# Attention's heads one step later, in pairs on TensorE, with five buffers of turned probabilities

### What is the reference?

```python
h = tokens(x)                                  # patches @ W + b + positions, and a class token in front
# attention, on layernorm(h)
q, k, v = split(n @ w_attn + b_attn)
a  = merge(softmax(q k^T) v)                   # within each image, 37 keys
a1 = merge(softmax(q mk^T) mv)                 # against 100 memory slots, shared by all images
alpha = sigmoid(concat(a, a1) @ w_alpha + b_alpha)
h = h + (alpha * a + (1 - alpha) * a1) @ w_proj + b_proj
# feed-forward, on n2 = layernorm(h): two of 8 experts for each token, 192 -> 768 -> 192
top2 = top_k(softmax(n2 @ gate_w + gate_b), 2), shares made to sum to 1
y = sum over top2 of share * (gelu(n2 @ w1[e] + b1[e]) @ w2[e] + b2[e])
h = h + y + bk_scale * (clip(green_features(n2 @ v_w)) @ out_w + out_b)
```

### What was edited?

Heads are computed five steps behind the scores instead of four; for the last five units they stay one step behind their own transposition, where they were. In even steps the heads stand at the end of TensorE's step, in odd steps at its start, so that the heads of two steps are neighbours. From step 23 on, they stand where they stood. `PTs` has five buffers, not three. Since a tile's stages are counted from its last unit's heads, the stages of tiles 0, 1 and 2 all come one step later on every engine; those of tiles 3 and 4 keep their steps. The code of ScalarE, VectorE and GpSimd is otherwise untouched.

```diff
-        NPT = 3
+        NPT = 5
         PTs = sb("PTs", [P, NPT, 512])
...
-        LAG_PROBS, LAG_HEADS = 3, 4
+        LAG_PROBS, LAG_HEADS = 3, 5
         PROBS = [i + LAG_PROBS for i in range(NU)]
         HEADS = [i + LAG_HEADS for i in range(NU)]
         PROBS[-1] = PROBS[-2]
-        HEADS[-1] = HEADS[-2]
+        for k in range(1, 6):
+            HEADS[-k] = PROBS[-k] + 1
+
+        def heads_first(i):
+            return i % 2 == 1 and i < NU
...
+            def heads_of(i):
+                for j in range(NU):
+                    if i == HEADS[j]:
+                        heads(j)
+
             for i in range(STEPS):
+                if heads_first(i):
+                    heads_of(i)
                 if i < NU:
                     scores(i)
                 for j in range(NU):
                     if i == PROBS[j]:
                         transposes(j)
-                for j in range(NU):
-                    if i == HEADS[j]:
-                        heads(j)
+                if i >= NU:
+                    heads_of(i)
                 for t in range(T):
                     if i == BLEND[t]:
                         blend(t)
...
                     if i == RANK[t]:
                         rank(t)
+                if i < NU and not heads_first(i):
+                    heads_of(i)
```

### Where does the old version spend its time?

The page is one execution under the profiler, slowest core; times in us unless marked ns, Lnnn a source line. Parts: engine busy times, 40 slices in busy tenths (PEclk is TensorE's granted clock), DMA queues, the critical chain, the costliest instruction groups (busy, mean ns, idle before and its releaser), DMA issues.

```text
span 215.0 us, 4716 instructions
## 1 busy us (share of the span) xinstructions
PE 192.9 (90%) x1558; PEld 164.5 (77%) x1558; DVE 108.3 (50%) x433; ACT 81.3 (38%) x275; POOL 91.4 (42%) x113
## 2 busy tenths in 40 slices
PE   7998798799987988878759799999999999999993
PEld 5896585456765856657544489999999999999982
DVE  5006275845445486565757046777777823100143
ACT  2007435698575774675120332322222222322100
POOL 8973000375583765876374003222223322435200
PEclk9999699999999999999958999999999999999999
DMA  6980015599999930101124885678778777651232
GB/s 174 394 191 22 0 34 143 79 225 221 192 166 336 422 124 18 40 0 40 37 68 96 226 231 160 149 163 172 154 175 189 169 161 152 152 130 18 26 98 85
DMA packets 18441, 30.28 MB, mean 141 GB/s; under 512 B 1703, under 2 KB 14969, under 8 KB 17906
## 3 DMA queue, kind: packets, MB, share of 16 engines
q1 hardware_dynamic: 15650, 27.57, 48.9%
q0 software_dynamic: 2768, 2.41, 8.0%
HBM read 22.03 MB, written 7.93 MB: 139 GB/s over the span
## 4 chain that ended last, share of the span: by engine, by line
PE 68%; DVE 10%; issue 7%; ACT 6%; POOL 4%; DMA 2%; SPq 1%; DVEq 0%; ACTq 0%; POOLq 0%
PE ps L1302 15%; PE ps L1289 11%; PE ps L1290 11%; PE ps L1187 4%; PE ps L1042 3%; ACT Eb L655 3%; PE ps L1122 3%; PE ps L1170 3%; POOL Eb L544 2%; PE ps L1032 2%; DVE mx L807 2%; PE ps L1094 2%; PE ps L1141 2%; PE ps L1095 2%; PE ps L1278 2%
## 5 line engine op out<-in xcount | busy, mean ns | idle before, releaser
L597 POOL DMA_INDIRECT sums<-mid,slot_row x15 | 23.6, 1572 | 59.5 <-DVE mid L978 46.4
L1289 PE MATMUL ps<-XT,early 128*128 128x128 f32 x204 | 39.6, 276 | 0.6 <-ACT XT L733 0.6
L1290 PE MATMUL ps<-XT,early 128*128 128x128 f32 x204 | 39.4, 275 | 0.0
L739 ACT ACTIVATE mid<-ps 128x384 f32<-128x384 f32 x34 | 16.7, 491 | 57.7 <-PE ps L1290 57.7
L1302 PE MATMUL ps<-early,mid 128*128 x204 | 36.0, 326 | 0.0
L544 POOL TENSOR_TENSOR Eb<-Eb,rs 128x400 f32<-128x400 f32 (+2 forms) x23 | 20.2, 879 | 37.0 <-DVE rs L834 36.8
L1302 PEld LDWEIGHTS ps<-early,mid 128*128 128x128 f32 x204 | 32.8, 190 | 0.0
L1289 PEld LDWEIGHTS ps<-XT,early 128*128 128x128 f32 x204 | 31.0, 192 | 1.0 <-issue 1.0
L1290 PEld LDWEIGHTS ps<-XT,early 128*128 128x128 f32 x204 | 31.0, 192 | 0.0
L978 DVE TENSOR_SCALAR mid<-ps,mid 128x192 f32<-128x192 f32 x17 | 7.1, 418 | 31.6 <-PE ps L1302 28.7
L655 ACT ACTIVATE Eb<-ps,mx 128x100 f32<-128x100 f32 (+1 forms) x60 | 19.8, 344 | 5.9 <-DVE mx L807 3.0
(11 more groups left out here) (192 smaller groups left out, 349.0 us busy)
## 6 DMA issues: line engine op xcount, KB each, us to landing
early<-in_w SPq DMA_DIRECT2D x17, 576.0 KB
early<-in_w SPq DMA_DIRECT2D x4, 1152.0 KB, 17.0
slots_in<-zero SPq DMA_DIRECT2D x1, 3977.0 KB, 24.4
pT<-in_patches SPq DMA_DIRECT2D x6, 392.0 KB, 6.9
mid<-slots_in SPq DMA_DIRECT2D x17, 97.0 KB, 3.5
vrep<-values SPq DMA_DIRECT2D x2, 384.0 KB
wsb<-in_weights SPq DMA_DIRECT2D x1, 720.0 KB
wsb<-in_weights SPq DMA_DIRECT2D x1, 438.8 KB
```

Of the source, the lines that this page charges most:

```text
L597: pool.indirect_dma_start(out=sums, out_offset=bass.IndirectOffsetOnAxis(ap=slot_row[:, b:b + 1], axis=0), in_=ysb[:, b % 3, :], in_offset ...
L739: act.activation(hT[:, b % 2, 3 * n:3 * n + 3, :], ps[:, 2 * (b % 2) + n, 0:3 * P].rearrange("p (f m) -> p f m", f=3), ACT.Gelu_apprx_tanh ...
L1289: pe.matmul(o, W1[:, w, 0, P * f:P * f + P], XT[:, b % 2, 0, :], start=True, stop=False)
L1290: ins = pe.matmul(o, W1[:, w, 1, P * f:P * f + P], XT[:, b % 2, 1, :], start=False, stop=True)
```

### How long did it take before?

| what | value |
|---|---|
| median of 3 runs | 215.98 us (215.31 to 219.6) |
| profiled execution, its own time | 216.84 us |
| its span in the profile | 215.0 us |
| mean granted TensorE clock | 0.974 |
| TensorE matmul busy | 192.9 us, 90% |
| TensorE weight load busy | 164.5 us, 77% |
| VectorE busy | 108.3 us, 50% |
| ScalarE busy | 81.3 us, 38% |
| GpSimd busy | 91.4 us, 42% |

### What was expected?

The prediction took TensorE as nearly full, idling mostly for ScalarE's copies of transposed probabilities before mem units' heads. It summed 215.98 - 4.0 (wait removed) + 1.2 (other waits) to about 213.2 us, range 211.2 to 215.6.

### Did it help?

The edit cost 2.0% of the run time.

The changed kernel took 220.08 us (median of 4 runs, 219.18 to 220.83) against 217.43 us for the kernel before (4 runs, 215.31 to 219.6): a ratio of 1.0204, 95% interval 1.0118 to 1.029. It is slower by about 2%; 213.2 us were forecast, counted from 215.98 us, the median of the first three of these four. Ratios here compare undisturbed executions alone, while medians take in all of them, so the two can differ. The profiled execution took 220.69 us with a span of 218.9 us and a mean granted clock of 0.961 (before: 216.84 us, 215.0 us, 0.974).

A forecast was written before the change was run, and what follows sets the result against it.

The forecast's parts named there:

- TensorE was the engine to look at: Where the change acts, TensorE was taken as nearly full: 9.11 of 10 us from 70 to 80.
- ScalarE's copies of the turned probabilities held it: Before mem units' heads, TensorE idles until ScalarE has copied that unit's transposed probabilities: 4.6 us in all.
- about 4.0 us of this wait: Waits before heads, on TensorE's path: 4.6 - 0.96 + 0.39, about 4.0 us to be had by order alone.
- 1.2 us would come back as other waits: About 1.2 us returns at normalised-token waits, where tile 1's normalisation stands behind a self unit's division, and at ScalarE's banks.
- At ScalarE's banks: Waits at ScalarE's banks, put inside the about 1.2 us that comes back, with no size of their own.
- tile 1's turn would wait behind a self unit's division: Tile 1's normalisation stands behind a self unit's division, a longer chain than a mem unit's; inside the about 1.2 us.
- the tail would come out about even: Tile 2's turn and gate fill the 1.03 us gap before the last projection; its placing precedes tile 3's choice: about even.
- pairs would send bursts to the other engines: Uneven scores burden VectorE, ScalarE, GpSimd; TensorE waits for divisions or banks; tail lengthens: about 217.5 us; slower by over 2%: 0.06.

The follow-up runs named there:

- the change, second trace: The changed kernel run once more, unaltered, against the kernel before, beside the next run on the same chip: ratio 1.0052 (0.9996 to 1.0108).

### Why was the prediction wrong?

The change does three things: heads five steps behind the scores instead of four, heads of two steps side by side ("pairs"), and, as a consequence of the first, the stages of tiles 0 to 2 (blend, projection, turn, gate, rank) one step later ("late stages"). A unit is one piece of attention: a self unit holds all heads of two images, a mem unit four heads of a tile of 128 tokens against the memory slots. The turn is the transposition of a tile's normalised tokens. Attention's length in the traces takes them apart. The last column counts from each kernel's first scores to its first multiplication behind the last rank. The tail of that stretch is thinly filled and runs partly at half clock in every kernel, the one before too, for 1.5 to 5.3 us. So another column stops ahead of it, at the heads of unit 19, the first of the last tile:

| kernel | stages | pairs | half clock up to unit 19 | up to unit 19, us | attention, us |
|---|---|---|---|---|---|
| before, four steps | old | no | none | 58.55 | 75.44 |
| four steps | late | no | none | 59.02 | 76.78 |
| five steps, five buffers | old | no | none | 55.91 | 73.21 |
| five steps, five buffers | late | no | none | 57.18 | 74.64 |
| five steps, five buffers | old | yes | none | 59.55 | 76.03 |
| the change, its two long waits filled with idle multiplications | late | yes | none | 59.47 | 76.77 |
| the change, second trace | late | yes | one stretch | 60.69 | 78.15 |
| the change, first trace | late | yes | two stretches | 62.40 | 79.87 |

**The main cause.** The extra distance does pay; the order around it takes more than that back. With old stages and no pairs, five steps (three units and the last five kept their old distance) took 214.23 us against 217.29 us (ratio 0.9847, 0.9794 to 0.9901), faster by 1.5%. Adding pairs to that costs 2.8 us of attention (3.6 up to unit 19), adding the late stages 1.4 us (1.3), both together 3.6 us (3.6), with no half clock ahead of the tail. The two costs don't add up; why isn't shown. The long waits they bring are then often followed by half clock, at 1.4 us for one stretch and 3.1 us for two. Each row is one trace.

**Point by point.** That TensorE was the engine to look at, and that ScalarE's copies of the turned probabilities held it: right. That about 4.0 us of this wait could be had: right for the wait itself, which fell from 4.6 to 0.7 us.

That 1.2 us would come back as other waits, before the turn and at ScalarE's banks: this is the step that failed. With the two long waits filled, and so with no half clock ahead of the tail, attention took 76.77 us against 75.44 before although 3.9 us of the old wait had gone, so about 5.2 us had come back, over four times the 1.2. The sum 215.98 - 4.0 + 1.2 had the wrong sign. Even without pairs and late stages twice the 1.2 came back: the old wait of 4.6 us was gone there and 2.2 us were gained. TensorE was earlier, and waits that the old one had hidden came out: up to 1.3 us before a turn, 1.2 us before a gate and 1.0 us before heads whose bank isn't copied yet. Three more things were missed or made too small:

- Tile 0's turn and tile 1's blend fell together into step 15. That step transposes a self unit, which takes two of ScalarE's three banks, so the two stages make four uses of three banks and the blend must wait until ScalarE has copied the self unit. It cost 1.75 us in every kernel with late stages whose wait was left unfilled (four steps with late stages alone, the change, the change without pairs) and not in one with old stages. Before, they stood in step 14, whose mem unit takes one bank. "At ScalarE's banks" was in the prediction, without counting the uses in each step.
- That tile 1's turn would wait behind a self unit's division was foreseen, inside the 1.2 us. It took 1.52 us without pairs and 2.21 us with them. With late stages but heads at four steps it took 0.39 us, as it did before (0.40): the late place alone doesn't bring this wait, TensorE must also come earlier by the longer distance. Pairs lengthen it, since that step's heads then stand behind the turn: work that could have filled the wait comes after it. With pairs and old stages the 2.21 us stood before tile 0's turn instead, where five steps alone already brought 1.34 us.
- Pairs move work from in front of a copy to behind it, and bring heads of the mem kind next to each other, which share one bank. When the first finishes a tile, the second waits for ScalarE's copy of it. Before the heads of unit 14 that was 0.77 us in the change, 1.71 us with pairs and old stages, and 0.45 us with neither. Tile 0's blend, which has the next unit's heads behind it in the change, waited 1.26 us for such a copy; without pairs it didn't. The prediction did not look at this bank. The Trainium skill (PSUM — Partial Sum Buffer, "PSUM bank collisions raise a hardware error") says that access must be guarded for a whole bank and its 32-partition quadrant, whatever the addresses, so the unused half of that bank would not do as a second buffer. No run here tried the half.

That nothing happens to the clock: assumed without a word, and wrong. Behind the waits of 1.75 and 2.21 us the granted clock stood at 0.50, and a group of four blend multiplications went from 0.60 to 1.06 us. With the same waits filled by idle multiplications there was no half clock, and attention took 76.77 us. The Trainium skill (TensorE: Matmul & The Clock Gate, "The HAM clock gate") has it that activity is what releases the throttle. The traces fit that but don't prove it alone, since the 1.75 us wait was also followed by full clock in three traces that left it unfilled. The other executions point the same way: in the five of each that enter the ratios, the mean granted clock was 0.975 to 0.984 with the waits filled, and 0.969 in four and 0.976 in one of the change. In time, this part isn't settled: the filled kernel's ratio of 1.0044 can't be told from the 1.0052 of the change beside it. In its trace the gain in attention was gone by the experts, which began at 124.02 us behind a wait of 1.37 us for their first tokens, against 123.79 us in the change's second trace.

That the tail would come out about even was nearly right: from unit 19's heads on, attention took 17.5 us after and 16.9 us before.

That pairs would send bursts to the other engines and give 217.5 us was named as the way to a slower time. Its direction was right: with pairs and old stages the kernel took 218.44 us against 217.11 (ratio 1.0127, 1.0044 to 1.021). Its mechanism was half right: TensorE waited for banks, but hardly for divisions directly (0.6 us after, once, before a mem unit's transposes).

How far the change is slower stays open within limits: 2.0% (1.2 to 2.9%) in the first comparison and 0.5% (0.0 to 1.1%) in the second. The parts in the table are single traces, and for the change without pairs they disagree with the times: attention was 0.8 us shorter than before, and the kernel took 218.65 us against 217.11.

### What carries over to other kernels?

When a step distance changes, list everything that is counted from it, and for every step where a stage lands, count the uses of each ring of banks in that step: a fixed pattern of large and small units makes a shift by one step a different schedule. Take the extra distance and keep the old places of the rest; here that turned a loss of 0.5 to 2% into a gain of 1.5%. Before putting work side by side, look at what each piece must have copied out before the next may start, and leave independent work in front of the long waits, not behind them.

### What did the runs show of the hardware?

The same wait of TensorE doesn't always bring half clock. The wait of 1.75 us before tile 1's blend was followed by a granted clock of 0.50 in the first trace of the change and by 1.00 in the second, in the kernel before with late stages and in the change without pairs; a wait of 2.21 us was followed by full clock in the kernel with pairs and old stages. Where it falls, a stretch costs some 1.2 to 1.7 us (60.69 - 59.47 and 62.40 - 60.69 up to unit 19's heads). The setup shows it too: with a mean clock of 1.00 from 20 to 36 us two kernels reached their first scores at 35.35 and 35.42 us, and the kernel before, with 0.89 there, at 37.06 us; the change, with half clock from 8 to 12 us instead, came to 37.02 us.

The clock rows don't explain every late setup. The change without pairs had 1.00 in every row up to there and reached its first scores last, at 39.44 us: ten small multiplications at 6 us took 3.57 us and the next fifty 10.74 us, where the kernel before took 1.89 and 8.39 us for them. Why isn't shown. So two executions of the same kernel can differ by more than the change that is studied, and the length of a stage at full clock compares better than the span.
